# Decoder layer: tokens and context handed over turned, roots of the first norm spread by DMA, a new order of the stages

**Trace summary.** How to read it: one execution, slowest core, us unless ns; L and a number is a source line. 1 busy time by engine, 2 the same in 40 slices (tenths; PEclk the granted TensorE clock), 3 DMA queues, 4 the chain that set the end, 5 groups by cost and what they waited for, 6 DMA issues and landing times.

```text
span 187.0 us, 3178 instructions
## 1 busy us (share of the span) xinstructions
PE 138.2 (74%) x1016; PEld 121.3 (65%) x1016; DVE 156.9 (84%) x353; ACT 125.1 (67%) x293; POOL 99.0 (53%) x98
## 2 busy tenths in 40 slices
PE   0038899798999999999999999999987664400000
PEld 0023878786989889898898988989886553400000
DVE  0489678999999999999999999989888782589990
ACT  2112147578798988989889898898998737593000
POOL 4453286586775868758687586775342092100000
PEclk9999999999999999999999999999999667555555
DMA  5900421503404033040330404100000000136737
GB/s 136 209 6 0 109 74 40 109 22 88 108 5 110 9 103 90 19 113 10 102 98 14 109 14 98 53 4 2 0 2 4 0 0 0 45 104 187 214 123 224
DMA packets 26085, 12.87 MB, mean 69 GB/s; under 512 B 1363, under 2 KB 26070, under 8 KB 26070
## 3 DMA queue, kind: packets, MB, share of 16 engines
q1 hardware_dynamic: 25494, 12.49, 25.1%
q10 hardware_dynamic: 576, 0.20, 0.6%
HBM read 8.49 MB, written 4.19 MB: 68 GB/s over the span
## 4 chain that ended last, share of the span: by engine, by line
PE 57%; DVE 25%; ACT 5%; issue 5%; DMA 2%; SPq 2%; DVEq 1%; POOL 1%
PE wide L834 7%; PE o_ps L801 7%; PE h_ps L789 7%; PE wide L850 6%; PE s_ps L820 6%; PE m_ps L811 6%; PE p_ps L748 4%; DVE gate L662 3%; PE h_ps L748 3%; PE s_ps L748 3%; DVE bn L579 3%; PE t_ps L748 3%; DVE yT L559 3%; PE m_ps L748 2%; DVE gate L670 2%
## 5 line engine op out<-in xcount | busy, mean ns | idle before, releaser
L579 DVE BATCH_NORM_STATS2 bn<-xs 128x6 f32<-128x256 f32 x96 | 35.5, 421 | 7.6 <-DMA xs<-in_x 6.4
L325 POOL TENSOR_TENSOR xn<-xs,bn 128x512 f32<-128x512 f32 x16 | 21.9, 1370 | 24.8 <-DVE bn L579 24.8
L427 ACT ACTIVATE probs<-s_ps,negmax,rstd 128x120 f32<-128x120 f32 x64 | 23.6, 450 | 11.3 <-DVE negmax L617 11.3
L453 ACT ACTIVATE xn<-xs,shift,rstd 128x128 f32<-128x128 f32 x64 | 26.2, 482 | 1.6 <-DVE shift L552 1.5
L344 POOL TENSOR_TENSOR att<-att,mapb_all 128x512 f32<-128x512 f32 x16 | 20.3, 1268 | 12.0 <-DVE att L573 12.0
L316 POOL TENSOR_TENSOR xn<-xn,rstd 128x512 f32<-128x512 f32 x16 | 16.7, 1042 | 12.9 <-DVE rstd L550 12.9
L850 PE MATMUL wide<-block_in,xn3T 128*128 128x129 f32 x128 | 19.1, 297 | 5.2 <-ACT xn3T L443 4.2
L559 DVE TENSOR_TENSOR_SCAN yT<-decay_row,h_ps 128x512 f32<-128x512 f32 x16 | 19.4, 1210 | 2.6 <-PE h_ps L789 2.6
L850 PEld LDWEIGHTS wide<-block_in,xn3T 128*128 128x128 f32 x128 | 17.2, 209 | 6.1 <-ACT gate L449 2.7
L834 PE MATMUL wide<-c_mapped,probsT 120*128 120x129 f32 x128 | 18.7, 291 | 0.8 <-ACT probsT L436 0.8
L801 PEld LDWEIGHTS o_ps<-w_outT,yT 128*128 128x128 f32 x128 | 17.6, 200 | 1.9 <-DVE yT L559 1.4
(11 more groups left out here) (93 smaller groups left out, 296.9 us busy)
## 6 DMA issues: line engine op xcount, KB each, us to landing
xs<-in_x SPq DMA_DIRECT2D x16, 256.0 KB, 3.5
out<-gate SPq DMA_DIRECT2D x8, 512.0 KB, 3.2
c_in<-in_ctx SPq DMA_DIRECT2D x16, 240.0 KB, 3.3
w_nat<-in_L_attn_w_in ACTq DMA_DIRECT2D x1, 64.0 KB, 2.6
w_nat<-in_L_attn_w_out ACTq DMA_DIRECT2D x1, 64.0 KB, 4.2
w_nat<-in_L_xattn_map_W ACTq DMA_DIRECT2D x1, 64.0 KB, 4.1
mapb_all<-in_L_xattn_map_b SPq DMA_DIRECT2D x1, 64.0 KB, 3.8
block_in<-in_L_ffn_w_block SPq DMA_DIRECT2D x1, 64.0 KB, 3.2
```

Source lines behind the costliest of these rows:

```text
L325: nc.gpsimd.tensor_tensor(xn2[:, g % U], xs[:, g], mean.unsqueeze(2).broadcast_to([P, J, D]), ALU.subtract).then_inc(xn2_ready, 1)
L427: last = nc.scalar.activation(probs[:, g % U, j], s_view[:, j], ACT.Exp, bias=negmax[:, g % V, j:j + 1], scale=stat(rstd, g, LN2)[:, j:j + 1])
L453: last = nc.scalar.activation(dst[:, j], xs[:, g, j], ACT.Identity, bias=stat(shift, g, which)[:, j:j + 1], scale=stat(rstd, g, which)[:, ...
L579: last = nc.vector.bn_stats(pair, xs[:, g, j:j + 2].rearrange("p j d -> p d j"))
```

**Old kernel.**

- time, median of 3 runs: 189.18 us (186.52 to 215.32)
- profiled execution: its own time, and its span: 188.8 us, 187.0 us
- busy in the span: PE, DVE, ACT, POOL: 138.2, 156.9, 125.1, 99.0 us
- busy in the stretch 80 to 100 us: PE, DVE, ACT, POOL: 20.00, 19.38, 17.80, 14.24 us
- transposes of one group of tokens or of context on PE in that stretch (chain of waits): 0.44 us each
- the product of the bias rows on PE, one of each group, 60 to 120 us: 0.381 us mean
- last scan of the recurrence (group 15) starts at: 132.33 us

**Task.**

```python
def layer(x, ctx, mask, ...):             # x (64,128,128), ctx (64,120,128), float32
    # 1. norm, linear recurrence over the 128 tokens
    h = einsum('btd,ed->bte', layernorm(x), w_in) + b_in
    state_t = sigmoid(a) * state_(t-1) + b * h_t           # scan along t, y = all states
    x = x + einsum('btd,ed->bte', y, w_out) + b_out
    # 2. norm, attention onto the masked context
    s = einsum('bph,bqh->bpq', layernorm(x), ctx) * mask
    p = softmax(s) * mask
    alpha = p / (sum(p) + 1e-13)
    x = x + relu(einsum('bph,oh->bpo', alpha @ ctx, map_W) + map_b)
    # 3. norm, feed-forward of the 96 best-scored of 128 tokens, the others pass
    n = layernorm(x)
    top = top_k(n @ w_router, 96)
    return x + n.at[top].set(gelu(n[top] @ w_block))
```

**Modification.** The host code of `kernel()` lays out tokens both as rows (`x`) and turned (`xT`), the context turned only (`cT`), and the output in the order of its tiles. The first norm's centring is folded into the input weights by one product with a centring matrix; its roots scale the turned tokens by column. For the groups 0 and 1 the roots are spread over the partitions by transposes; for all others four DMAs per group store the columns of roots into one SBUF row (`store_roots`), and one DMA spreads that row over 128 partitions (`load_roots`); GpSimd multiplies. The mask is stored in four copies in HBM and spread by DMA in the same way. Biases of the recurrence and of its output are summed into one tile, which GpSimd adds to the tokens. The context's bias is added when the attended rows are scaled, relu runs on ScalarE, the sum behind it on GpSimd. The stages stand further apart and in another order on every engine. SyncE's queue issues, for each group g: `store_roots(g)`, then the tokens of g + 1, the context and mask of g, the turned tokens of g + 1, `load_roots(g)`.

```diff
-V = 4
+UL = 3
+COPIES = 4
+V = 8
+LEAD = 4
+TRAIL = 3
+DIRECT = 2
...
+        xT_in = sb("xT_in", [P, UL, J, S])
+        root_row = sb("root_row", [1, U, J, S])
+        root_all = sb("root_all", [P, UL, J, S])
+        xTs = sb("xTs", [P, U, J, S])
+        cT_in = sb("cT_in", [P, UL, J, Q])
+        mask_all = sb("mask_all", [P, UL, J, Q])
+        c_masked = sb("c_masked", [P, U, J, Q])
         c_mapped = sb("c_mapped", [Q, NG, J, D + 1])
...
-        AHEAD = {LN1: 2, LN2: 0, LN3: -2}
+        AHEAD = {LN1: LEAD, LN2: 0, LN3: -TRAIL}
...
+            def load_tokens(g):
                 if has(g):
-                    wait_slot(sp, bn1_done, g)
-                    sp.dma_start(xs[:, g], x_dram[g]).then_inc(x_loaded[g % U], 16)
-                    wait_slot(sp, masked_turned, g)
-                    sp.dma_start(c_in[:, g % U], ctx_dram[g]).then_inc(c_loaded[g % U], 16)
-
-            load(0)
-            load_soon()
-            load(1)
-            load_later()
+                    wait_slot(sp, bn1_done, g, UL)
+                    sp.dma_start(xs[:, g], x[g]).then_inc(x_loaded[g % UL], 16)
...
+            def store_roots(g):
+                if has(g) and g >= DIRECT:
+                    wait_root(sp, rstd_ready, g, LN1)
+                    wait_slot(sp, xTs_ready, g)
+                    for j in range(J):
+                        sp.dma_start(root_row[0:1, g % U, j], stat(rstd, g, LN1)[:, j:j + 1]).then_inc(root_stored[g % UL], 16)
+
+            def load_roots(g):
+                if has(g) and g >= DIRECT:
+                    wait_slot(sp, xTs_ready, g, UL)
+                    sp.wait_ge(root_stored[g % UL], J * landed(g, DIRECT))
+                    row = flat(root_row[0:1, g % U]).unsqueeze(1)
+                    sp.dma_start(flat(root_all[:, g % UL]), row.broadcast_to([1, P, J * S])).then_inc(root_loaded[g % UL], 16)
+
+            load_tokens(0)
+            load_mask()
+            load_turned(0)
+            load_tokens(1)
+            load_bias()
+            load_turned(1)
+            store_mask()
+            load_context(0)
+            load_map()
+            load_mask_rows(0)
+            load_tokens(2)
+            load_context(1)
+            load_mask_rows(1)
+            load_turned(2)
             for g in range(2, NG):
-                load(g)
+                store_roots(g)
+                load_tokens(g + 1)
+                load_context(g)
+                load_mask_rows(g)
+                load_turned(g + 1)
+                load_roots(g)
+                if g == 2:
+                    load_rest()
...
+            def scale_turned(g):
+                if not has(g) or g < DIRECT:
+                    return
+                pool.wait_ge(xT_loaded[g % UL], landed(g))
+                pool.wait_ge(root_loaded[g % UL], landed(g, DIRECT))
+                wait_slot(pool, h_done, g)
+                nc.gpsimd.tensor_tensor(flat(xTs[:, g % U]), flat(xT_in[:, g % UL]), flat(root_all[:, g % UL]),
+                                        ALU.mult).then_inc(xTs_ready, 1)
+
+            def mask_context(g):
+                if not has(g):
+                    return
+                pool.wait_ge(cT_loaded[g % UL], landed(g))
+                pool.wait_ge(mask_loaded[g % UL], landed(g))
+                wait_slot(pool, scores_done, g)
+                wait_slot(pool, mapped_done, g)
+                nc.gpsimd.tensor_tensor(flat(c_masked[:, g % U]), flat(cT_in[:, g % UL]), flat(mask_all[:, g % UL]),
+                                        ALU.mult).then_inc(masked_ready, 1)
+
+            def add_bias(g):
+
+                if not has(g):
+                    return
+                if g == 0:
+                    pool.wait_ge(bias_made, 1)
                 wait_group(pool, bn1_done, g)
-                wait_slot(pool, xn1_turned, g)
-                mean = stat(bn, g, LN1)[:, :, 1]
-                nc.gpsimd.tensor_tensor(xn1[:, g % U], xs[:, g], mean.unsqueeze(2).broadcast_to([P, J, D]),
-                                        ALU.subtract).then_inc(xn1_centred, 1)
-
-            def norm1(g):
-                if not has(g):
-                    return
-                wait_group(pool, xn1_centred, g)
-                wait_root(pool, rstd_ready, g, LN1)
-                nc.gpsimd.tensor_tensor(xn1[:, g % U], xn1[:, g % U], stat(rstd, g, LN1).unsqueeze(2).broadcast_to([P, J, D]),
-                                        ALU.mult).then_inc(xn1_ready, 1)
+                nc.gpsimd.tensor_tensor(xs[:, g], xs[:, g], bias[:].unsqueeze(1).broadcast_to([P, J, D]),
+                                        ALU.add).then_inc(biased, 1)
...
+                wait_group(pool, att_clipped, g)
+                nc.gpsimd.tensor_tensor(xs[:, g], att[:, g % U], xs[:, g], ALU.add).then_inc(x2_ready, 1)
...
+                mask_context(kk - 4)
+                add_bias(kk - 2)
+                scale_turned(kk - 2)
+                sum_x2(kk - 7)
+                centre2(kk - 4)
...
+            def clip_attended(g):
+                if not has(g):
+                    return
+                wait_group(act, att_ready, g)
+                nc.scalar.activation(flat(att[:, g % U]), flat(att[:, g % U]), ACT.Relu).then_inc(att_clipped, 1)
...
+                guess(kk - 5)
+                if kk - 5 == -LEAD:
+                    make_decay()
+                copy_mapped(kk - 5)
+                copy_x2(kk - 9)
+                copy_x1(kk - 5)
+                norm3(kk - 8)
+                if kk - 8 == NG - 1:
                     gelu(0)
-                exponentials(kk - 3)
-                copy_x(kk - 1)
-                copy_gate(kk - 6)
-                copy_mapped(kk - 2)
-                copy_probs(kk - 3)
-                guess(kk - 2)
-                if kk - 2 == -2:
-                    exp_a()
-                    copy_w_out()
-                    copy_map_W()
+                clip_attended(kk - 7)
+                copy_probs(kk - 6)
+                copy_gate(kk - 9)
+                exponentials(kk - 5)
...
+            def scale_directly(g):
+
+                if not has(g) or g >= DIRECT:
+                    return
+                dve.wait_ge(xT_loaded[g % UL], landed(g))
+                wait_group(dve, roots_turned, g)
+                nc.vector.tensor_tensor(xTs[:, g % U], xT_in[:, g % UL], (p_ps, t_ps)[g][:], ALU.mult).then_inc(xTs_ready, 1)
...
-                row = inv[:, g % V].unsqueeze(2).broadcast_to([P, J, D])
-                nc.vector.tensor_tensor(att[:, g % U], wide_view[:, :, 0:D], row,
-                                        ALU.mult).then_inc(att_scaled, 1)
+                wait_slot(dve, x2_ready, g)
+                for j in range(J):
+                    last = nc.vector.scalar_tensor_tensor(att[:, g % U, j], wide_view[:, j, 0:D], inv[:, g % V, j:j + 1],
+                                                          mapb_all[:], ALU.mult, ALU.add)
+                last.then_inc(att_ready, 1)
...
-                nc.vector.tensor_reduce(peak[:, g % V], s_view, AX_X, ALU.max, negate=True).then_inc(peak_ready, 1)
+                nc.vector.tensor_reduce(peak, s_view, AX_X, ALU.max, negate=True).then_inc(peak_ready, 1)
                 wait_group(dve, peak_ready, g)
                 wait_root(dve, rstd_ready, g, LN2)
-                nc.vector.tensor_tensor(negmax[:, g % V], peak[:, g % V], stat(rstd, g, LN2), ALU.mult).then_inc(max_ready, 1)
+                nc.vector.tensor_tensor(negmax[:, g % V], peak, stat(rstd, g, LN2), ALU.mult).then_inc(max_ready, 1)
...
+                scan(kk - 3)
+                if kk - 3 == 0:
+                    scale_directly(1)
+                    sum_bias()
+                    make_columns()
+                invert(kk - 7)
+                newton(kk - 5)
+                if kk - 5 == -LEAD:
+                    scale_directly(0)
+                scale_attended(kk - 7)
+                if kk - 7 == NG - 1:
+                    rank(0, 0, 4)
                 stats1(kk)
-                scan(kk - 2)
-                newton(kk - 3)
-                if kk - 3 == -2:
-                    fold_b_in()
-                    copy_w_in()
-                    copy_mask()
-                    part_biases()
-                    make_decay()
-                invert(kk - 4)
-                scale_attended(kk - 4)
-                if kk - 4 == NG - 1:
-                    rank(0, 6, CHAIN)
-                maximum(kk - 3)
-                if kk - 3 == NG - 1:
-                    rank(0, 0, 3)
-                sum_x1(kk - 2)
-                stats2(kk - 2)
-                sum_x2(kk - 4)
-                stats3(kk - 4)
-                if kk - 4 == NG - 3:
+                if kk - 0 == 0:
+                    invert_decay()
+                if kk - 0 == 1:
+                    scale_w_out()
+                    scan_bias()
+                stats2(kk - 4)
+                maximum(kk - 5)
+                sum_x1(kk - 3)
+                stats3(kk - 7)
```

(97 more changed lines are left out.)

357 lines of the change are left out of this document (146 added, 211 removed).

**Forecast.** A loop through SyncE's load queue was to bound the kernel: period about 11 us in nine full iterations, 8.6 to 10.3 in four before; last scan about 171 us plus 55 us drain, span 226, time 228 us, range 206 to 248.

**Outcome.** The kernel now needs 53.3% more time.

The changed kernel takes 288.93 us (median of 4 runs, 287.97 to 290.48) against 189.23 us: 1.533 times the time before, 95% interval 1.518 to 1.549. The ratio leaves out one run of the kernel before in a slower state (215.32 us). The forecast was 228 us, with a range up to 248.

What follows compares the result with a forecast made beforehand.

Steps and rivals of the forecast that it cites:

- The loop: SyncE's load queue, from group 3: newton(kk-5), four root stores, tokens kk, stats1(kk) in one iteration; period about 11 us.
- the sum "5.3 us": SyncE's queue, newton step to tokens: four store issues, about 1.8 us, plus 3.5 us until tokens land.
- the price: Issuing one root store on SyncE's queue: 0.43 to 0.58 us even for a 0.5 KB column.
- VectorE's part of the loop: VectorE in order: three pairs of statistics, maximum and product, sum, scan, newton with first step; together about 5.8 us.
- The drain: After the last scan, at about 171 us: taken as 55 us, as in the kernel before.
- The engines' gain: TensorE loses 8 transposes and bias matmul, about 1.1 us a group; by engine work alone, period about 6.7 us.

**Why the prediction had the direction right and the size wrong.**

- **The loop was read rightly from the order of the queue.** The prediction said that the tokens of a group are issued only behind the four root stores of the group before, which wait for the newton step of the iteration that needs the tokens, and that this makes a period of about 11 us. That loop is there: with the spread of the roots made to read 128 partitions instead of one (which leaves the roots of most groups out of the result) and nothing else changed, the mean period is 10.7 us, the last scan comes at 176.1 us (forecast 171), and the kernel takes 243.8 us, inside the forecast range of 206 to 248.
- **The step that failed is the sum "5.3 us" from the newton step to the tokens: four issues of about 1.8 us and 3.5 us to the landing.** It measured 8.7 us (127.58 to 136.29 us). The landing was about right (3.7). The issues of the four root stores took 4.44 us instead of 1.8: the price came from small columns at the start of the kernel before, with little in the queue, and here the spread issued 6 us before, which takes 12.6 us to land, was still under way. With the spread from 128 partitions the same four took 2.42 us, so the price was 0.6 us too low even then. VectorE's part of the loop was named at 5.8 us and measured 5.2.
- **The main cause of the measured time is the DMA that spreads the roots of the first norm out of one SBUF partition, which the prediction did not price at all.** It reads a 2 KB row of one SBUF partition for 128 partitions: 256 KB that land in 12.6 us, while the tokens, the same size from HBM, land in 3.7 us. Its 2,048-byte packets take 1.09 us where others take 0.084. With it the DMA engines are busy 84% of the time at 92 GB/s, the next stores take 4.44 us to be issued, and the tokens come behind those. Changing its source alone took 45 us off the 289 and left the DMA engines 45% busy.
- **The loop through the order is no cause by itself as long as the spread is there.** With the tokens issued a group earlier and the spread left, the kernel took 297.7 us: stores, spread, product and newton step make a loop of their own, 28.7 us for two groups. The two causes hide each other. With the source changed the earlier tokens are worth 23 us more (243.8 to 220.5 us), and without root transfers by DMA (roots spread by TensorE, tokens not behind stores) the kernel took 205.4 us.
- **The drain, what follows the last scan, was taken as before, 55 us; it is 68 us.** The attention follows the scan after four iterations instead of two; in the profile after the drain runs at 6 us an iteration (products of the attended rows start at 228.24, 234.25 and 240.36 us). The last such product starts 25.9 us behind the last scan (246.66 us), in the kernel before 13.9 us (146.21): that is 12.0 of the 13.2 us by which the drain grew. No version with the new spacing came under 65.8 us, none with the old one over 54.7. That it is the two iterations is read from the order and these starts; no run moved the spacing alone.
- **The engines' gain was real in kind, and smaller than its price.** Eight transposes and the bias product did leave TensorE, and the forecast's 1.1 us a group for them is what the chain of waits before shows (0.44, 0.41 and 0.22 us). But where it named a period of 6.7 us by the engines' work alone, no version with the new order of the stages came under 8.2 us in its middle, against 7.8 in the kernel before. These versions have the roots on TensorE, which brings four transposes a group back, and on VectorE small steps of two SBUF inputs wait over 1 us for GpSimd's operations: VectorE is busy 58.2 to 58.8 of 60 us in the three versions with the roots on TensorE. Two parts of the change that touch neither the roots nor the order of the stages, the context handed over turned and the maxima kept in PSUM, give the kernel before 183.8 us against 187.6 measured beside it (0.979, 0.973 to 0.985), and 179.8 against 188.8 with its start put in order. Most of the first gain is that of the maxima, which alone took 184.5 us.

**What to carry to other kernels.**

Before a small vector is spread by DMA, price the spread by its source: a row of one SBUF partition, read for 128 partitions, gave 21 GB/s here (256 KB in 12.6 us), and everything later in that queue pays. Walk each in-order queue for a load that stands behind something that its own consumer produces, and take issue costs from a queue as full as it will be. When a stage is moved further from its producer, add the iterations to the drain, and take such a change apart: here two of its parts gained about 4 us by themselves, and the whole cost 100.

**What the runs showed of the hardware that was not expected.**

- The rate of the spread. In the kernel after, a packet of 2,048 bytes of the spread takes 1.09 us; with all 16 DMA engines at it that is 16 x 2,048 / 1.09 us = 30 GB/s, an estimate. The Trainium skill, SBUF — State Buffer, section "Door 1: The DMA port swizzle", says that a transfer's rate depends on how many of 16 ports its partitions reach, and gives 27.6 GB/s for partitions that share one. By that figure, measured there at 1 MiB, 256 KB would take 9.5 us, an estimate. The rate of the packets agrees with it to about a tenth; the landing, 12.6 us with other loads in the queue, takes a third longer. No spread here was read from more than one and fewer than 128 SBUF partitions.
- The time to issue depends on what the queue holds. Four root stores cost SyncE 2.42 us with the spread from 128 partitions ahead of them, 4.44 us behind the one from a single partition and 6.23 us with tokens in between.
- Stores of 4-byte elements landed in 7.5 us in HBM (roots through a row in HBM) and in 2.0 us in SBUF (spread from 128 partitions); why they differ so was not settled. The row in HBM made the kernel slower, 355 us.
- VectorE's small operations with two SBUF inputs waited for GpSimd: 0.81 us for a product of 4 columns, 0.16 us when one input lay in PSUM; newton steps 1.14 and 1.19 us, then 0.18 and 0.17 us. The Trainium skill, SBUF — State Buffer, section "Who interferes with whom", says that such an instruction contends with a GpSimd instruction that reads SBUF, and that one with at most one SBUF input, outside the modes that use two ports, does not. The runs agree: the long steps ended 0.03 us behind an operation of GpSimd (95.80 us behind 95.77), each operation lost its wait with the second SBUF input, and the newton steps on either side that kept two took the wait over (0.15 to 1.21 us, and 0.17 to 0.76).
